# Third expert layer with stationary weights, experts summed in PSUM, the routing weight multiplied into its input

## The chip, the cores and the metric

The kernel runs on one core of a Trainium2 chip. The metric is the device time of one execution in microseconds (us); lower is better. Every engine runs its own instruction list in order, and the engines meet at semaphores.

## The reference

A graph layer over 3125 nodes of 256 features: a normalised input goes through a graph convolution (25,000 edges, both directions, and self loops) and a linear attention block, and then through eight experts. The last part is what the change touches:

```
feat = mean(x, axis=0)                       # one batch, so x itself
w = softmax(feat @ Wr + br)                  # 8 routing weights per node
h = relu(bn(x @ W1[e] + b1[e]))              # every expert, every node
h = relu(bn(h @ W2[e] + b2[e]))
y = h @ Wo[e] + bo[e]
out = sum over e of w[:, e] * y[e]
```

## The kernel before

The 3136 padded nodes are 28 tiles of 112 (`P`); four tiles (`TG`) are a group of 448 nodes (`GN`), and there are seven groups (`NG`). A prologue counts edges, writes a table of scaled node features to DRAM and prepares weights; it ends near 270 us. Then the function `group(g, prepare, ahead)` runs once for each group on each engine. It does the experts of group g and, between them, prepares group q = g + 1: POOL gathers rows of the table (`tile_gathers`, L418, eight indirect DMAs of 128 rows a half tile, two buffers `G`), PE sums them by one-hot matrices (`agg`, L1338) and makes the node features (`mlp`, `project`, `route`). `prepare` is false for the last group, `ahead` for the last two. The order of the work is written out by hand for each engine, as lists of calls with waits on semaphores; `after` is a wait that falls away at zero.

Node features lie transposed (256 features on two times 128 partitions, 448 nodes along the free dimension). Matmuls are in f32r with operands split into a high and a low half, three products each: high by high, high by low, low by high. For expert e, `layer1` (L1411 to L1413) and `layer2` (L1425 to L1431) hold the weights stationary and stream 448 columns; `expert_relu` on ScalarE (L617) evacuates PSUM into `t1` or `t2`, `expert_high` (L627) copies the high half, and `cut_low` on VectorE (L1069) subtracts for the low half. In the loop over experts PE does layer 1 of e + 1, layer 2 of e and layer 3 of e - 1.

`layer3` (L1434 to L1446) before holds the activations stationary, one tile of 112 nodes at a time, and streams 256 weight columns: 24 matmuls for four tiles, into four half banks `YP`. `add_expert` on VectorE (L1161) then reads each from PSUM, multiplies it by the node's routing weight (a scalar per partition) and adds it to `acc`, so 32 such instructions a group. The output bias of a tile is the routing weights times `bo`: `w_transpose` (L1521), a copy (`w_transposed`, L1142), and per tile a plain f32 matmul with `bo4` (`bias`, L1526), to which `add_bias` (L1147) adds the residual `x1` to give `xb`. `router_weights` (L1138) makes `wn` after the last expert addition of the group before. SP stores `acc` (L349) and loads `xg` and the base rows `bs`.

The bank MP that `bias` writes is shared with `project`, so `bias` waits for the previous reader by `mp_free` (`small_bank`, L1461).

Of the kernel before, what the change touches and what calls it, by code (L numbers as in the profile page):

```python
# [41 lines left out]
CONSTS = 16  # L42
# [14 lines left out]
def build(nc, x_d, edges_d, wffn_d, bn_d, wsm_d, col_d, row_d, bo_d, out_d):  # L57
# [10 lines left out]
    cnt_d = nc.dram_tensor("cnt_d", [NP], f32).ap()  # L68

    ctx = ExitStack()  # L70
    with ctx:
# [22 lines left out]
        bo4 = sb("bo4", [32, TG, D], f32)  # L94
# [52 lines left out]
        wst = sb("wst", [128, 3, 2, D], f32, pro)  # L147
        pro.close()
# [9 lines left out]
        acc = sb("acc", [P, TG, D], f32)  # L158
# [13 lines left out]
        wn = sb("wn", [P, TG, EXP], f32)  # L172
        wT = sb("wT", [TG * EXP, P], f32)
        whi = sb("whi", [128, EXP, 3, 2, D], f32r)
        with ExitStack() as raw:
# [13 lines left out]
        YP = [B[4][:P, 0:D], B[4][:P, D:2 * D], B[5][:P, 0:D], B[5][:P, D:2 * D]]  # L189
# [13 lines left out]
            "xs_hi tb_ready tb_out0 tb_out1 tb_out2 tb_out3 tb_out4 tb_out5 tb_out6 own_out win_in idx_ready "  # L203
# [12 lines left out]
            "l1_ps l1_act l1_hi l1_lo l2_ps l2_act l2_hi l2_lo y_ps y_used out_sent"  # L216
# [5 lines left out]
        FROM_ONE = ("l1_act", "l1_lo", "l2_act", "l2_lo", "y_ps", "out_sent")  # L222
# [43 lines left out]

        def a0_count(q):

            return 0 if alone(q) else q * 9 - 1
# [3 lines left out]
        def _(sp):  # L273
# [12 lines left out]
            sp.wait_ge(S["consts"], 1)  # L286
            for t in range(TG):
                sp.dma_start(bo4[EXP * t:EXP * t + EXP, t, :], bo_d).then_inc(S["bo_in"], 16)
            sp.dma_start(wst[:, :, :, :], wffn_d[:, 0, :, :, :]).then_inc(S["w_in0"], 16)

            for i in range(4):
                sp.wait_ge(S["xn_ready"], 7 * i + 7)
                sp.dma_start(self_d.rearrange("(t p) d -> p t d", p=P)[:, 7 * i:7 * i + 7, :],
                             xn[:, 7 * i:7 * i + 7, :]).then_inc(S["own_out"], 16)

# [38 lines left out]
            def group_loads(q, tiles):  # L334

                for t in range(tiles):
                    sp.wait_ge(S["mp_free"], q * 8 + (t + 1))
                    load_base(q * TG + (t + 2), t % 2)

            sp.wait_ge(S["g_ps"], 2)  # L340
            load_xg(1)
            group_loads(0, TG)
            ov = out_d.rearrange("(g t p) d -> g p t d", t=TG, p=P)

            def store(g):

                sp.wait_ge(S["y_used"], (g + 1) * (EXP * TG))
                settle(sp)
                sp.dma_start(ov[ds(g, 1)].rearrange("g p t d -> p (g t) d"), acc[:, :, :]).then_inc(S["out_sent"], 16)  # L349

            with sp.Fori(0, NG - 2) as g:

                sp.wait_ge(S["g_ps"], g * 2 + 4)
                load_xg(g + 2)
                group_loads(g + 1, TG)
                store(g)
            group_loads(NG - 1, 2)
            store(NG - 2)
            store(NG - 1)
            after(sp, "out_sent", NG * 16)  # L360


        @block.gpsimd
        def _(pool):
# [8 lines left out]
            pool.memset(bo4[:, :, :], 0.0).then_inc(S["consts"], 1)  # L373
# [109 lines left out]
        def _(act):  # L483

            act.wait_ge(S["consts"], 2)
# [14 lines left out]

            act.wait_ge(S["bn_v"], 1)
# [163 lines left out]

            def load_weights(e):
# [30 lines left out]
            def group(g, prepare, ahead):  # L697
                q = g + 1
                if prepare:
                    agg_high(q, 0)  # L700
                    mlp(q)
# [38 lines left out]
            with act.Fori(0, NG - 2) as g:  # L740
                group(g, True, True)
            group(NG - 2, True, False)
            group(NG - 1, False, False)


        @block.vector
        def _(dve):
# [49 lines left out]
            dve.wait_ge(S["consts"], 4)  # L797
# [32 lines left out]

            dve.wait_ge(S["wsm_in"], 16)
# [272 lines left out]
            def residual(q, t):  # L1104

                dve.wait_ge(S["mp_ps"], q * 8 + (t + 1))
                dve.tensor_tensor(x1[:, t, :], mp_of(q, t), bs[:, t % 2, 0, :], ALU.add).then_inc(S["mp_free"], 1)
# [27 lines left out]
            def router_weights(q):  # L1135
                dve.wait_ge(S["r_sum"], q * 2 + 2)
                after(dve, "y_used", q * (EXP * TG))
                dve.tensor_tensor(wn[:, :, :], lg2[:, :, :], bc_in(sm[:, :], EXP), ALU.mult).then_inc(S["w_ready"], 1)  # L1138
# [5 lines left out]
            def add_bias(g, t):  # L1144

                dve.wait_ge(S["mp_ps"], g * 8 + (t + 5))
                dve.tensor_tensor(xb[:, t, :], MP, x1[:, t, :], ALU.add).then_inc(S["mp_free"], 1)  # L1147

            def add_expert(g, e):
                for t in range(TG):  # L1150
                    i = g * (EXP * TG) + (e * TG + t)
                    if t % 2 == 0:
                        after(dve, "y_ps", i + 2)
                    if e == 0:

                        dve.wait_ge(S["mp_free"], g * 8 + (t + 5))
                        dve.wait_ge(S["w_ready"], g + 1)
                        after(dve, "out_sent", g * 16)
                    else:
                        dve.wait_ge(S["y_used"], i - 3)  # L1160
                    dve.scalar_tensor_tensor(out=acc[:, t, :], in0=YP[t], scalar=wn[:, t, e:e + 1],  # L1161
                                             in1=xb[:, t, :] if e == 0 else acc[:, t, :],
                                             op0=ALU.mult, op1=ALU.add).then_inc(S["y_used"], 1)


# [26 lines left out]
            def group(g, prepare, ahead):  # L1192
                q = g + 1
                if prepare:
                    agg_cut(q, 0)
                w_transposed(g, int(not prepare))
                if prepare:
                    mlp(q)
                add_bias(g, 0)
                if prepare:  # L1200
                    one_hot(q * TG + 1, 1)
                add_bias(g, 1)
                cut_low("l1", g, 1)
                cut_low("l2", g, 0)
                for e in range(1, EXP - 1):
                    if e == 1:
                        add_bias(g, 2)

# [8 lines left out]
                    if e == 1:  # L1217
                        add_bias(g, 3)
# [4 lines left out]
                    cut_low("l1", g, e + 1)  # L1223
                    if prepare and e in (1, 2, 4):
                        residual(q, e // 2)
                    if prepare and e == 6:
                        scales(q, 3)
                        x2_cut(q, 1)
                    cut_low("l2", g, e)
                    if prepare and e in (1, 3, 5):  # L1230
                        agg_cut(q, e // 2 + 1)
                    add_expert(g, e - 1)
# [5 lines left out]
                if prepare:  # L1238
                    x2_cut(q, 3)
                cut_low("l2", g, EXP - 1)  # L1240
                add_expert(g, EXP - 2)
# [3 lines left out]
                add_expert(g, EXP - 1)  # L1245
                if prepare:
                    router_weights(q)

            with dve.Fori(0, NG - 2) as g:
                group(g, True, True)  # L1250
            group(NG - 2, True, False)
            group(NG - 1, False, False)


        @block.tensor
        def _(pe):
# [136 lines left out]
            pe.wait_ge(S["bo_in"], 16 * TG)  # L1393
# [5 lines left out]

            pe.sem_inc(S["y_ps"], 1)  # L1400
# [33 lines left out]
            def layer3(g, e):  # L1434
# [3 lines left out]
                for t in range(TG):  # L1438
                    w = slice(t * P, t * P + P)
                    if e and t % 2 == 0:  # L1440
                        pe.wait_ge(S["y_used"], m * TG + (t - 2))
                    for k in range(2):
                        pe.matmul(YP[t], h2[:, 0, k, w], whi[:, e, 2, k, :], start=k == 0, stop=False)  # L1443
# [183 lines left out]
```

## Time and profile before

| what | value |
|---|---|
| median of 3 runs | 895.99 us |
| lowest and highest run | 893.14, 900.23 us |
| the profiled execution | its span is 898.4 us; no other time of it is given |
| PE busy in the span | 799.9 us (89%) |
| VectorE, ScalarE, POOL busy | 520.8, 448.4, 518.6 us (58%, 50%, 58%) |

The profile names PE (TensorE matmul), PEld (its weight loads), DVE (VectorE), ACT (ScalarE), POOL (GpSimd) and SP. Lines are those of the kernel before. In a timeline a row has the start, the length, the engine, the line and operation, the tiles written and read, a count where like instructions are merged, and in brackets how long the engine sat idle before and what released it. Matmuls overlap, so the distance between starts tells their pace, not their length.

### The profile page before, as it was taken

The page shows a single profiled execution, that of the slowest core. Times are in us where ns is not written, and L with a number is a line of the kernel's source. Part 1 is how long each engine was busy: PE and PEld are TensorE (multiplying, and loading weights), DVE is VectorE, ACT ScalarE, POOL GpSimd, SP SyncE. Part 2 cuts the span into 40 slices and gives each one's busy share as a digit, 9 for nine tenths or more (in the row PEclk, how much of TensorE's full clock was granted, in tenths as well). Part 3 has the DMA queues.
Part 4 walks back from the last instruction along what each step waited for, and adds up shares of the span by engine and source line. Part 5 has one row for each costly group of instructions (what it writes and reads, how often), then busy time and mean ns, then how long its engine had stood idle before and what let it go on. Part 6 is the DMA issues. An engine that isn't in the chain of part 4 may idle for free.

```text
span 898.4 us, 15106 instructions
## 1 busy us (share of the span) xinstructions
PE 799.9 (89%) x4724; PEld 724.4 (81%) x4724; DVE 520.8 (58%) x1091; ACT 448.4 (50%) x746; POOL 518.6 (58%) x527
## 2 busy tenths in 40 slices
PE   0739199996659999999999999999999999998996
PEld 0739167775648999899989998999999998987995
DVE  4896857774474556455655555455455554554453
ACT  2820734541475645555555555555555555454552
POOL 4370467667637677767767776676777777400000
PEclk9999999997869999999999999999999999999998
DMA  9640455555854333533343334433533333200000
GB/s 231 215 143 1 122 166 169 163 159 176 269 182 124 102 105 106 151 109 105 104 144 114 104 109 137 114 102 100 155 104 109 108 109 99 81 1 22 1 1 21
DMA packets 54276, 104.05 MB, mean 116 GB/s; under 512 B 13767, under 2 KB 36839, under 8 KB 54116
## 3 DMA queue, kind: packets, MB, share of 16 engines
q0 software_dynamic: 23520, 65.17, 25.8%
q1 hardware_dynamic: 25684, 26.54, 9.9%
q10 hardware_dynamic: 5040, 11.93, 3.6%
q8 instruction: 17, 0.28, 0.1%
q14 instruction: 15, 0.12, 0.0%
HBM read 84.32 MB, written 19.28 MB: 115 GB/s over the span
## 4 chain that ended last, share of the span: by engine, by line
PE 82%; DVE 6%; DMA 4%; issue 3%; POOL 2%; ACT 1%; SPq 1%; DVEq 0%; POOLq 0%; ACTq 0%; PEldq 0%
PE bank L1338 11%; PE bank L1443 6%; PE bank L1444 6%; PE bank L1445 6%; PE bank L1411 5%; PE bank L1425 5%; PE bank L1412 5%; PE bank L1413 5%; PE bank L1431 5%; PE bank L1426 5%; PE bank L1261 5%; DMA x_all<-x_in 2%; PE bank L1526 2%; POOL G L418 2%; DVE oneB L779 2%
## 5 line engine op out<-in xcount | busy, mean ns | idle before, releaser
L418 POOL DMA_INDIRECT G<-table_d,idx x448 | 466.0, 1040 | 184.1 <-issue 148.0
L617 ACT ACTIVATE t<-bank,bnbi,bnsc 128x448 f32<-128x448 f32 x224 | 156.1, 722 | 160.5 <-PE bank L1431 81.8
L1069 DVE TENSOR_TENSOR h<-t,h 128x896 fp32r<-128x896 f32 x112 | 121.8, 1092 | 192.0 <-ACT h L627 192.0
L627 ACT ACTIVATE h<-t 128x896 fp32r<-128x896 f32 x112 | 105.6, 949 | 68.0 <-PE bank L1445 67.7
L1443 PE MATMUL bank<-whi,h 128*112 128x256 f32 x448 | 130.4, 291 | 3.8 <-DVE acc L1161 3.8
L1444 PE MATMUL bank<-wlo,h 128*112 128x256 f32 x448 | 129.2, 288 | 0.0
L1445 PE MATMUL bank<-whi,h 128*112 128x256 f32 x448 | 129.0, 288 | 0.0
L1338 PE MATMUL bank<-G,oh 128*112 128x512 f16 x448 | 114.8, 400 | 4.6 <-DMA G<-table_d,idx 4.6
L1338 PEld LDWEIGHTS bank<-G,oh 128*112 128x112 f16 x448 | 100.7, 283 | 8.4 <-DMA G<-table_d,idx 4.9
L1411 PE MATMUL bank<-x2T,whi 128*128 128x448 f32 x224 | 89.9, 401 | 0.9 <-DVE x2T L1101 0.9
L1161 DVE SCALAR_TENSOR_TENSOR acc<-bank,wn,acc 112x256 f32<-112x256 f32 x196 | 81.7, 476 | 10.0 <-PE bank L1445 10.0
L1261 PE MATMUL bank<-oneB,oneA 125*49 125x64 f16 x425 | 49.6, 294 | 41.6 <-DVE oneB L779 41.6
L1443 PEld LDWEIGHTS bank<-whi,h 128*112 128x112 f32 x448 | 81.2, 181 | 4.7 <-issue 4.3
L1425 PE MATMUL bank<-h,whi 128*128 128x448 f32 x224 | 84.1, 375 | 0.0
L1261 PEld LDWEIGHTS bank<-oneB,oneA 125*49 125x49 f16 x425 | 48.9, 177 | 42.1 <-DVE oneB L779 42.1
L1412 PE MATMUL bank<-x2T,whi 128*128 128x448 f32 x224 | 82.8, 370 | 0.0
L1413 PE MATMUL bank<-x2T,wlo 128*128 128x448 f32 x224 | 82.2, 367 | 0.0
L1444 PEld LDWEIGHTS bank<-wlo,h 128*112 128x112 f32 x448 | 81.7, 182 | 0.5
L1426 PE MATMUL bank<-h,wlo 128*128 128x448 f32 x224 | 82.1, 367 | 0.0
L1445 PEld LDWEIGHTS bank<-whi,h 128*112 128x112 f32 x448 | 81.6, 182 | 0.0
L1431 PE MATMUL bank<-h,whi 128*128 128x448 f32 x224 | 54.9, 367 | 0.0
L1425 PEld LDWEIGHTS bank<-h,whi 128*128 128x128 f32 x224 | 42.0, 188 | 8.1 <-issue 4.8
(224 smaller groups left out, 1354.9 us busy)
## 6 DMA issues: line engine op xcount, KB each, us to landing
G<-table_d,idx POOLq DMA_INDIRECT x448
xnT_d<-xT ACTq DMA_DIRECT2D x28, 224.0 KB, 2.2
xg<-xnT_d SPq DMA_DIRECT2D x7, 896.0 KB, 5.3
wraw<-wffn_in ACTq DMA_DIRECT2D x7, 768.0 KB, 7.2
x_all<-x_in SPq DMA_DIRECT2D x4, 784.0 KB, 12.1
self_d<-xn SPq DMA_DIRECT2D x4, 784.0 KB, 7.1
base_d<-x_all POOLq DMA_DIRECT2D x4, 784.0 KB, 5.1
table_d<-tb POOLq DMA_DIRECT2D x14, 224.0 KB, 3.7
```

What stands on the lines that cost most here:

```text
L418: pool.indirect_dma_start(G[:, u, s, :], None, table_d, bass.IndirectOffsetOnAxis(ap=idx[:, k, u * US + s:u * US + s + 1], axis=0),).then_ ...
L617: act.activation(buf[:, c, :], banks[c][:, 0:GN], ACT.Relu, bias=bnbi[:, l, e, c:c + 1], scale=bnsc[:, l, e, c:c + 1]).then_inc(S[name + " ...
L1261: ins = pe.matmul(CNT[:CA, 0:CB], oneA[:, k, :, j], oneB[:, k, :, j], start=first and j == 0, stop=last and j == CH - 1, skip_group_check= ...
L1338: ins = pe.matmul(AGG[:P, :], oh[:, half, :, s], G[:, half, s, :], start=half == 0 and s == 0, stop=half == 1 and s == US - 1)
L1411: pe.matmul(H1P[c][:, 0:GN], whi[:, e, 0, k, w], x2T[:, 0, k, :], start=k == 0, stop=False)
L1412: pe.matmul(H1P[c][:, 0:GN], whi[:, e, 0, k, w], x2T[:, 1, k, :], start=False, stop=False)
L1413: ins = pe.matmul(H1P[c][:, 0:GN], wlo[:, e, 0, k, w], x2T[:, 0, k, :], start=False, stop=k == 1)
L1425: pe.matmul(H2P[c][:, 0:GN], whi[:, e, 1, k, w], h1[:, 0, k, :], start=k == 0, stop=False)
L1426: pe.matmul(H2P[c][:, 0:GN], wlo[:, e, 1, k, w], h1[:, 0, k, :], start=False, stop=False)
L1443: pe.matmul(YP[t], h2[:, 0, k, w], whi[:, e, 2, k, :], start=k == 0, stop=False)
L1444: pe.matmul(YP[t], h2[:, 0, k, w], wlo[:, e, 2, k, :], start=False, stop=False)
L1445: ins = pe.matmul(YP[t], h2[:, 1, k, w], whi[:, e, 2, k, :], start=False, stop=k == 1)
```

## The change

- `layer3` holds the weights stationary and streams the 448 nodes, as the other layers do: 12 matmuls per expert. All eight experts add into the same two PSUM banks (`YP` is now the banks 4 and 5).
- The routing weight goes into the layer's input: `weigh` on VectorE multiplies `t2` by `wb` between relu and high half of layer two, for each expert. `wb` holds one expert's weights on all 128 partitions.
- For that `w_transposed` makes a plain copy, a high and a low half; SP writes them to DRAM (`send_weights`), reads an expert's row back broadcast (`load_weight`, two buffers), and reads 24 rows for the bias (`load_rows`).
- The bias is one pair of matmuls per group (`bias`) that starts the accumulation, from `bos`: high, high and low half of `bo`.
- After the last expert ScalarE and VectorE each evacuate a bank (`y_out`); in the next group PE transposes the result back (`out_transpose`, two for a tile), VectorE adds it to the residual (`out_add`), which `hold` has copied from `x1` to `xb`, and SP stores `xb`. `residual` of the next group's first tile waits for `hold`.
- Gone: `add_expert`, `add_bias`, the bias matmul per tile. `router_weights` no longer waits for expert additions. Group 0 is taken out of the loop.

The core of the diff, first SP:

```diff
+            def send_weights(g, last):
...
+                sp.wait_ge(S["mt_lo"], mt_count(g, W_AT - last) + 1)
...
+                sp.dma_start(wt_d.rearrange("k r n -> r k n"), wT[:, :, :]).then_inc(S["wt_out"], 16)
+                sp.wait_ge(S["wt_out"], g * 16 + 16)
...
+            def group(g, prepare, ahead):
+                q, last = g + 1, int(not prepare)
+                send_weights(g, last)
+                load_weight(g, 0)
+                load_rows(g)
+                if ahead:
+                    sp.wait_ge(S["g_ps"], g * 2 + 4)
+                    load_xg(g + 2)
+                if not isinstance(g, int) or g:
+                    store(g - 1)
+                sp.wait_ge(S["wr_used"], g + 1)
+                load_weight(g, 1)
+                for e in range(EXP - 2):
+                    if prepare and e in (1, 2, 4) and (ahead or e < 4):
+                        next_base(q, e // 2)
+                    sp.wait_ge(S["l2_mul"], g * EXP + (e + 1))
+                    load_weight(g, e + 2)
+                if ahead:
+                    next_base(q, 3)
```

ScalarE (and `y_out(g - 1)` at the start of its `group`):

```diff
             def expert_high(l, g, e):
                 name, buf, hi = (("l1", t1, h1), ("l2", t2, h2))[l]
                 m = g * EXP + e
-                after(act, name + "_act", m * 2 + 2)
                 if l:
-                    after(act, "y_ps", m * TG)
+                    after(act, "l2_mul", m + 1)
+                    after(act, "l3_done", m)
+                else:
+                    after(act, name + "_act", m * 2 + 2)
```

VectorE, functions and the start of its `group`:

```diff
-                dve.tensor_copy(wT[:, :], MT[0:TG * EXP, 0:P]).then_inc(S["mt_lo"], 1)
...
+                dve.tensor_copy(wT[:, 0, :], w)
+                dve.tensor_copy(wT[:, 1, :].bitcast(f32r), w).then_inc(S["wt_hi"], 1)
+                dve.wait_ge(S["wt_hi"], g + 1)
+                dve.tensor_tensor(wT[:, 2, :].bitcast(f32r), w, wT[:, 1, :], ALU.subtract).then_inc(S["mt_lo"], 1)
+
+            def y_out(g):
...
+                dve.tensor_copy(ysb[:, 1, :], YP[1][:, 0:GN]).then_inc(S["y_evac"], 1)
+
+            def out_add(g, t):
...
+                dve.tensor_tensor(xb[:, t, :], out_of(g, t), xb[:, t, :], ALU.add).then_inc(S["mp_free"], 1)
+
+            def hold(g):
...
+                dve.tensor_copy(xb[:, :, :], x1[:, :, :]).then_inc(S["held"], 1)
+
+            def weigh(g, e):
+
+                m = g * EXP + e
+                after(dve, "l2_act", m * 2 + 2)
+                dve.wait_ge(S[f"wb_in{e % 2}"], (g * (EXP // 2) + (e // 2 + 1)) * 16)
+                dve.tensor_tensor(t2[:, :, :], t2[:, :, :], bc_out(wb[:, e % 2, :], 2), ALU.mult)\
+                    .then_inc(S["l2_mul"], 1)
...
+                if sent:
+                    y_out(g - 1)
                 if prepare:
                     agg_cut(q, 0)
                 w_transposed(g, int(not prepare))
+                if sent:
+                    out_add(g - 1, 0)
                 if prepare:
                     mlp(q)
-                add_bias(g, 0)
+                if sent:
+                    out_add(g - 1, 1)
                 if prepare:
                     one_hot(q * TG + 1, 1)
-                add_bias(g, 1)
                 cut_low("l1", g, 1)
+                if sent:
+                    out_add(g - 1, 2)
+                    out_add(g - 1, 3)
+                else:
+                    dve.sem_inc(S["mp_free"], TG)
+                weigh(g, 0)
                 cut_low("l2", g, 0)
```

In VectorE's loop over experts `hold(g)` follows the low half of layer 1 where e is 1, then comes the residual of a tile (e = 1, 2, 4), then `weigh(g, e)`, then the low half of layer 2; `weigh(g, 7)` stands after the last `x2_cut`. PE:

```diff
+                for c in range(2):
+                    w, out = slice(128 * c, 128 * c + 128), YP[c][:, 0:GN]
                     for k in range(2):
...
+                        pe.matmul(out, whi[:, e, 2, k, w], h2[:, 0, k, :], start=False, stop=False)
+                        pe.matmul(out, wlo[:, e, 2, k, w], h2[:, 0, k, :], start=False, stop=False)
+                        ins = pe.matmul(out, whi[:, e, 2, k, w], h2[:, 1, k, :], start=False,
+                                        stop=e == EXP - 1 and k == 1)
+                ins.then_inc(S["l3_done"], 1)
+
+            def bias(g):
+
+                pe.wait_ge(S["wr_in"], g * 32 + 32)
+                after(pe, "y_evac", g * 2)
+                for c in range(2):
+                    ins = pe.matmul(YP[c][:, 0:GN], bos[:, 128 * c:128 * c + 128],
+                                    wb[0:3 * EXP, 1, :].bitcast(f32r), start=True, stop=False)
+                ins.then_inc(S["wr_used"], 1)
...
                 w_transpose(g, last)
+                if sent:
+                    out_transpose(g - 1, 0, last)
                 layer1(g, 1)
-                bias(g, 0, last)
+                if sent:
+                    out_transpose(g - 1, 1, last)
                 layer2(g, 0, prepare)
-                bias(g, 1, last)
+                if sent:
+                    out_transpose(g - 1, 2, last)
+                else:
+                    pe.sem_inc(S["mp_ps"], TG)
                 for e in range(1, EXP - 1):
                     if prepare and e < 6:
                         agg(q * TG + (e + 2) // 2, e % 2)
                     if ahead and e == 6:
                         agg(q * TG + TG, 0)
-                    if e == 1:
-                        bias(g, 2, last)
+                    if e == 1 and sent:
+                        out_transpose(g - 1, 3, last)
                     layer1(g, e + 1)
                     if e == 1:
-                        bias(g, 3, last)
+                        bias(g)
```

## Rows read from the trace of the kernel before

**Rows 1.** Table by group: window: length, busy (instructions) by engine, clock, DMA.

```profile
269.60:363.10 93.50, 93.50 (x558) 87.04 (x558) 52.22 (x110) 49.84 (x76) 69.03 (x68) 0.98 0.39 109
363.10:455.05 91.95, 91.95 (x558) 85.55 (x558) 50.58 (x109) 49.76 (x76) 68.79 (x68) 1.00 0.40 116
455.05:548.48 93.43, 93.43 (x558) 87.02 (x558) 50.61 (x109) 49.75 (x76) 69.47 (x68) 0.98 0.40 116
...
640.41:732.31 91.90, 91.90 (x558) 85.56 (x558) 50.52 (x109) 48.71 (x75) 69.31 (x69) 1.00 0.41 118
```

**Rows 2.** POOL's groups in one group's window: busy, mean | idle before, releaser.

```profile
L418 POOL DMA_INDIRECT G<-table_d,idx x64 | 67.7, 1058 | 22.8 <-issue 18.7 <-PE bank L1338 4.1
L425 POOL COPY idx<-win 128x16 int32 x4 | 1.1, 264 | 0.6 <-PE bank L1338 0.6
```

**Rows 3.** Timeline of PE, layers three and one: start, length, engine, operation.

```profile
442.49 0.37 PE L1467 MATMUL bank<-ident,xn 112*128 112x112 f32 x2
442.68 0.37 PE L1443 MATMUL bank<-whi,h 128*112 128x256 f32 x1
442.88 0.28 PE L1444 MATMUL bank<-wlo,h 128*112 128x256 f32 x1
...
445.61 0.37 PE L1411 MATMUL bank<-x2T,whi 128*128 128x448 f32 x1
...
448.05 0.17 PE L1513 MATMUL bank<-wrs,x2T 128*112 128x8 f32 x1
```

**Rows 4.** Timeline of VectorE and POOL in that group.

```profile
418.07 1.09 DVE L1069 TENSOR_TENSOR h<-t,h 128x896 fp32r<-128x896 f32 x1 [1.16 <-ACT h L627]
418.18 1.82 POOL L418 DMA_INDIRECT G<-table_d,idx  x1 [0.31 <-issue]
...
419.08 1.66 DVE L1161 SCALAR_TENSOR_TENSOR acc<-bank,wn,acc 112x256 f32<-112x256 f32 x4
...
420.30 0.95 POOL L418 DMA_INDIRECT G<-table_d,idx  x1 [0.30 <-issue]
```

**Rows 5.** Timeline of the start of the next group, three engines.

```profile
457.72 0.26 PE L1521 MATMUL bank<-ident,wn 112*32 112x112 f32 x1
...
458.02 0.26 DVE L1142 COPY wT<-bank 32x112 f32<-32x112 f32 x1 [2.80 <-PE bank L1521]
...
461.10 0.42 DVE L1147 TENSOR_TENSOR ags<-bank,x 112x256 f32<-112x256 f32 x1 [0.43 <-PE bank L1526]
...
463.32 1.34 ACT L617 ACTIVATE t<-bank,bnbi,bnsc 128x448 f32<-128x448 f32 x2 [2.11 <-PE bank L1431]
...
463.62 0.68 PE L1526 MATMUL bank<-bo,wT 32*112 32x256 f32 x2
...
464.23 2.09 PE L1338 MATMUL bank<-G,oh 128*112 128x512 f16 x8
...
464.56 1.78 ACT L627 ACTIVATE h<-t 128x896 fp32r<-128x896 f32 x2
465.54 2.10 DVE L1069 TENSOR_TENSOR h<-t,h 128x896 fp32r<-128x896 f32 x2 [0.78 <-ACT h L627]
...
466.25 0.68 PE L1526 MATMUL bank<-bo,wT 32*112 32x256 f32 x2
...
478.04 1.28 ACT L655 ACT_TABLE_LOAD   x1
```

**Rows 6.** Timeline of the last group, its start and its end.

```profile
823.88 0.27 PE L1521 MATMUL bank<-ident,wn 112*32 112x112 f32 x1 [1.26 <-DVE wn L1138]
...
888.32 0.53 PE L1443 MATMUL bank<-whi,h 128*112 128x256 f32 x1 [3.10 <-DVE acc L1161]
...
893.79 0.88 DVE L1161 SCALAR_TENSOR_TENSOR acc<-bank,wn,acc 112x256 f32<-112x256 f32 x2 [1.68 <-PE bank L1445]
```

**Rows 7.** DMA issues: queue, count, size, median us to landing.

```profile
xnT_d<-xT ACTq DMA_DIRECT2D x28, 224.0 KB, 2.2
...
p_rowv<-row_in SPq DMA_DIRECT2D x1, 644.5 KB, 16.1
```

More of the change, by code:

```diff
@@ L332, in _, with store @@
                 load_base(t, t % 2)
[L334 to L338, printed above, removed]
+            ov = out_d.rearrange("(g t p) d -> g p t d", t=TG, p=P)
+            def store(g):
+                sp.wait_ge(S["mp_free"], out_count(g) + TG)
+                settle(sp)
+                sp.dma_start(ov[ds(g, 1)].rearrange("g p t d -> p (g t) d"), xb[:, :, :]).then_inc(S["out_sent"], 16)
@@ L357, in _ @@
[L357 to L360, printed above, removed]
+            for t in range(TG):
+                next_base(0, t)
+            group(0, True, True)
+            with sp.Fori(1, NG - 2) as g:
+                group(g, True, True)
+            group(NG - 2, True, False)
+            group(NG - 1, False, False)
+            for t in range(TG):
+                sp.wait_ge(S["mp_free"], out_count(NG - 1) + (t + 1))
+                sp.dma_start(ov[NG - 1, :, t, :], xb[:, t, :]).then_inc(S["out_sent"], 16)
@@ L363, in _ @@
+            after(sp, "out_sent", (NG - 1 + TG) * 16)
         @block.gpsimd
@@ L738, in group @@
                     softmax(q)
-            with act.Fori(0, NG - 2) as g:
+            group(0, True, True)
+            with act.Fori(1, NG - 2) as g:
                 group(g, True, True)
@@ L1106, in residual @@
                 dve.wait_ge(S["mp_ps"], q * 8 + (t + 1))
+                if t == 0:
+                    after(dve, "held", q)
                 dve.tensor_tensor(x1[:, t, :], mp_of(q, t), bs[:, t % 2, 0, :], ALU.add).then_inc(S["mp_free"], 1)
@@ L1144, in add_bias @@
[L1144 to L1163, printed above, removed]
+                after(dve, "wt_out", g * 16)
@@ L1252, in _ @@
             group(NG - 1, False, False)
+            y_out(NG - 1)
+            for t in range(TG):
+                out_add(NG - 1, t)
         @block.tensor
@@ L1520, in w_transpose, with out_transpose @@
                 small_bank(mt_count(g, W_AT - last), g * 8 + 4)
-                pe.transpose(MT[0:TG * EXP, 0:P], wn[:, :, :].rearrange("p t e -> p (t e)"), ident[:P, :P])\
+                pe.transpose(MT[0:EXP * TG, 0:P], wn[:, :, :].rearrange("p e t -> p (e t)"), ident[:P, :P])\
                     .then_inc(S["mt_ps"], 1)
-            def bias(g, t, last):
-                small_bank(mt_count(g, W_AT - last) + 1, g * 8 + (4 + t))
-                pe.matmul(MP, wT[:, :], bo4[:, t, :], start=True, stop=True).then_inc(S["mp_ps"], 1)
+            def out_transpose(g, t, last):
+                pe.wait_ge(S["y_evac"], g * 2 + 2)
+                if isinstance(g, int) and g == NG - 1:
+                    pe.wait_ge(S["l1_act"], NG * EXP * 2 + 1)
+                    pe.wait_ge(S["l2_act"], NG * EXP * 2 + 1)
+                else:
+                    small_bank(mt_count(g + 1, W_AT - last) + 1, out_count(g) + t)
+                for c in range(2):
+                    ins = pe.transpose(out_of(g, t)[:, 128 * c:128 * c + 128], ysb[:, c, t * P:t * P + P],
+                                       ident[:, :])
+                ins.then_inc(S["mp_ps"], 1)
             agg_transpose(0, 0)
@@ L1587, in group @@
                 layer3(g, EXP - 1)
-            with pe.Fori(0, NG - 2) as g:
+            group(0, True, True)
+            with pe.Fori(1, NG - 2) as g:
                 group(g, True, True)
@@ L1592, in _ @@
             group(NG - 1, False, False)
+            for t in range(TG):
+                out_transpose(NG - 1, t, 1)
 def kernel(**inputs):
```

119 lines of the change are left out of this document (72 added, 47 removed).

## The prediction, made before the changed kernel ran

> **What bounds the kernel now.** I read the table by group first. In each full group PE is busy through the whole window, 91.95 of 91.95 us, with VectorE at about 50 and ScalarE at about 50 [rows 1]. So a group lasts as long as its matmuls; what VectorE loses is worth nothing by itself. Then I read POOL in one group, because the gathers of the next group must keep up: 64 gathers busy 67.7 us, 18.7 us of gaps between them, 1.1 us of index copies, together 87.5, and only 4.7 us in which POOL waited for PE [rows 2]. PE is the bound, but POOL stands 4.5 us behind it. Third came the timelines: of the layers on PE [rows 3], of a gather beside VectorE [rows 4], of the start of a group [rows 5], and of the end [rows 6].
>
> **Layer three.** Before, 24 matmuls of 256 columns; 442.88 to 445.61 are 23 of them, 0.119 each, 2.85 for an expert. Layer one, 12 matmuls of 448 columns, takes 445.61 to 448.05, 2.44 [rows 3]; the new layer three has that shape. It saves 0.41, eight times a group: 3.3.
>
> **Bias and output on PE.** Removed: four biases, 0.61 each (463.62 to 464.23) [rows 5], and about 0.13 for the slower matmul after it, an estimate: 3.0. Added: two matmuls of 448 columns at 0.20, 0.4; eight transposes, a pair at 0.19 plus 0.08 on the next matmul [rows 3], with 128 instead of 112 columns about 0.3 a pair, 1.2. PE without new waits: 91.95 - 3.3 - 3.0 + 1.2 + 0.4 = 87.3.
>
> **New waits on PE.** (a) The first output transpose stands right behind the transpose of the weights and waits for the copy of its result. Before, layer one lay between. That transpose begins at 457.72 and VectorE starts at 458.02, 0.26 for one such copy [rows 5]; now there are three, the last behind a semaphore: 1.1. Queued behind it: layer one of expert 1. (b) The fourth output transpose waits for out_add 2, which stands on VectorE behind the low half of layer one of expert 1. That one is done at 465.54 + 1.05 = 466.6, 3.0 after layer two ended at 463.62; out_add is like the bias addition, 0.42; so 3.5. PE gets there after one transpose (0.3) and the aggregation (464.23 to 466.25), 2.3 [rows 5]. Stall 1.2. (c) At the end of a group the last normalised tile waits on ScalarE behind the high half of layer two, which now waits for the weigh. Bounds 0 and a whole weigh, 1.1; I take 0.7. PE: 87.3 + 3.0 = 90.3.
>
> **The weigh in the chain.** weigh is 128x896 with two SBUF inputs, like the low-half subtraction: 1.09 [rows 4]. It stands between relu and high half of layer two; behind it on VectorE are the low halves, on ScalarE the next expert's relus. relu, high half of layer one, its low half, weigh, high half, low half: about 0.8 + 0.9 + 1.1 + 1.1 + 0.9 + 1.1 = 5.9 after layer two (pairs of 1.34, 1.78 and 2.10 in [rows 5]), and in three of eight steps the residual of a tile as well, some 1.2 (an estimate: one operation of 0.42 and two short ones), 7.1. PE meanwhile has layer three, layer one, layer two and mostly an aggregation, 2.44 x 3 + 1.6 = 8.9. Covered, with 1.8 to spare; uncovered it is 1.1 a step. VectorE sheds 32 expert additions (0.42 each, 1.66 for four, [rows 4]) and four bias additions, 15, and gains eight weighs (8.7), four output additions (1.7), and an evacuation, the hold copy and two small copies, some 2.3 by their sizes: nothing by itself.
>
> **SP and the DRAM trip.** The weights go out and come back broadcast before weigh 0. The nearest rows are 224 KB in 2.2 us and a row of 644.5 KB broadcast in 16.1 us, in the crowded first microseconds [rows 7]. I take 2.5 for each of two hops, nearest in size: weights at hand about 6.5 after 457.72, while weigh 0 cannot run before about 11, behind out_add 3. The weight of expert 1 waits for the bias matmul and stands behind the load of xg and the store, and lands at about 17; its weigh comes at about 20. Cost 0, up to some 5 a group if each hop took 8. A moved store and later loads of base rows wait on SP for nothing PE is near to.
>
> **POOL, where I think it is decided.** A gather that began 0.11 after a low-half subtraction took 1.82 instead of 0.95: it was held until that was over. One that began inside the expert additions, which read PSUM, took 0.95 [rows 4]. In the group the gathers lost 67.7 - 64 x 0.95 = 6.9 so, under 17 such operations of 1.09 (and some short ones): at most 0.4 each [rows 2]. weigh adds eight. What is removed did not hold. One that follows another at once costs less, since a gather slips in between and its successor starts after both; I take 0.33, 2.7, and 0.2 for the hold copy. Bounds: 0, and 0.87 each as in the row shown, 7.0. POOL: 87.5 + 2.9 = 90.4.
>
> The Trainium skill, SBUF — State Buffer, section Who interferes with whom, states that "A DVE instruction with two SBUF inputs contends with a GpSimd instruction that reads SBUF"; the trace agrees, by those 0.87 us. The same section infers that such an operation does not starve descriptor generation; by that alone weigh would cost POOL nothing, and the time would be the first rival's.
>
> **Sum.** PE 90.3 and POOL 90.4, with only two gather buffers between them: where PE's steps between aggregations are uneven, one waits for the other; 0.6 on top, an estimate. Period 91.0 for 91.95. Groups 0 to 4 and the first half of group 5, until the last aggregation: 5.5 x 0.95 = 5.2; two of the five windows took 1.5 more at granted clock 0.98 [rows 1], of which half is now hidden by POOL: 1.5. After the last gather, in group 5, four layers three, 1.6, less 0.4 for (c): 1.2. Last group: at its start evacuation, weights and (b) without the aggregation as cover come to about 1.3 more, although the wait for the router weights (1.26) goes [rows 6]; five steps at 0.41 give 2.0; at the end the last layer three waited 3.10 for the expert sum and then ran 888.3 to 893.8 at matmuls of 0.42, the lower level of the clock (1.2 GHz) [rows 6]. That sum is gone; relu, weigh, high and low halves leave a wait of some 2.2, so it starts about 1.3 earlier, and runs up to 2.5 faster if the clock holds; evacuation, transposes and a smaller store last about what additions and store did (from 893.8 to 898.4). I take 2.3. Together 3.0. Sum: 6.7 + 1.2 + 3.0 = 10.9. The profile gives the execution as its span, 898.4, with nothing stated around it: 887.5. The median of the runs, 896.0, lies 2.4 below that span; so I forecast **885 us** against it.
>
> **Rivals.** 1. The gathers are not held, or the waits (a) to (c) are covered: POOL keeps 87.5, PE comes to about 88. Then 4 x 5.5 + 1.5 + 4.2 = 28: 868. For it: PE without waits is 87.3. Against: the held gathers of [rows 4]; POOL has no more to give.
> 2. Nothing gained in the groups: waits of PE and POOL add instead of overlapping, and the period stays 92. Only the end gains: 892. For it: both are within 0.1 of each other, with two buffers.
> 3. Slower: the ring ScalarE, VectorE, ScalarE sets the pace. Behind weigh ScalarE still has the high half and in three steps a table load of 1.28 for the tile's deviation [rows 5]; relus 2.7, high 0.9, wait for low half, residual and weigh 3.4, high 0.9, then table load, deviation and two evacuations some 2.4 (an estimate): 10.3 a step, against 8.9 to 10.5 of PE. It decides once a step exceeds PE's; at 3 us over in three steps, half of it on top of the 91: 95.5 x 5.5 against 92.5 is +16, less 4: about 908. Against: ScalarE is busy only 50 of 92.
>
> **Chances.** Forecast 0.50, its own range 879 to 891; rival 1 0.20, rival 2 0.16, rival 3 0.14. About 1% can be told from no change, that is 887. Two thirds of the forecast's share and rival 1 make faster 0.53; the rest and rival 2 same 0.33; slower 0.14. Range 868 to 905: from rival 1 to just short of rival 3.
>
> **What would show it.** Right: layer three 12 matmuls in 2.44; a stall of about 1 before the first and fourth output transpose; gathers of 1.2 to 1.9 beside weigh, their busy time in a group near 70.5; POOL no longer waiting for PE, and PE waiting for gathers at times. Wrong: gathers at 67 as before; PE waiting for layer two's low half in every step; a group above 92 or below 89.

## The result and the profile after

Kernel after took 904.65 us (median of 12 runs), kernel before 896.87 beside it: ratio 1.0087, 95% interval 1.0062 to 1.0111. It is slower by 0.9%, where 885 and faster was forecast. The profiled execution of after has a span of 899.6 and is one of its quickest (its runs go from 898.97 to 908.66), so the profile shows less than the whole loss.

First comes the table by group of after (window and its length, busy time and instructions of PE, PE's weight loads, VectorE, ScalarE and POOL, granted clock, DMA share, GB/s). Then come PE's waits from 269 to 790 us (line that waited, what it waited for, us in total, times, longest), the chain by engine, and POOL's groups from 363 to 790 us, 427 us, in before and in after.

```profile
269.20:362.70 93.50, 90.39 (x456) 82.21 (x456) 47.84 (x86) 49.27 (x77) 72.77 (x66) 0.96 0.43 125
362.70:455.20 92.50, 89.94 (x464) 81.75 (x464) 47.89 (x88) 49.45 (x77) 73.02 (x70) 0.98 0.47 138
...
547.00:638.80 91.80, 88.44 (x466) 80.59 (x465) 47.92 (x88) 49.47 (x77) 71.43 (x67) 1.00 0.47 136
638.80:734.90 96.10, 90.71 (x466) 81.33 (x464) 47.90 (x88) 48.78 (x76) 76.22 (x72) 0.98 0.46 134
```

```profile
PE bank L1432 <- DMA G<-table_d,idx: 7.3, 6, 2.4
PE bank L1633 <- DVE ags L1235: 6.4, 5, 1.5
PE bank L1633 <- DVE wT L1221: 3.7, 4, 0.9
PE bank L1567 <- DVE x L1182: 2.2, 6, 0.4
```

```profile
PE 57%; POOL 14%; issue 10%; DVE 8%; DMA 5%; ACT 4%; SPq 0%; POOLq 0%; DVEq 0%; ACTq 0%; PEldq 0%
```

```profile
L418 POOL DMA_INDIRECT G<-table_d,idx x288 | 302.4, 1050 | 106.5 <-issue 91.9 <-PE bank L1338 14.5 <-POOL idx L425 0.2
L425 POOL COPY idx<-win 128x16 int32 (+1 forms) x17 | 4.6, 269 | 2.4 <-PE bank L1338 2.4
```

```profile
L473 POOL DMA_INDIRECT G<-table_d,idx x291 | 324.7, 1116 | 90.5 <-issue 85.7 <-PE bank L1432 2.7 <-POOL idx L480 2.1
L480 POOL COPY idx<-win 128x16 int32 (+1 forms) x17 | 8.2, 480 | 0.1
```

PE lost work, as forecast: about 88.4 busy in a group at full clock instead of 91.95 [rows 1]. The groups did not get shorter by that, because PE now waits, which it did nowhere in these windows before. Two of its waits are those forecast as (a), for `wT`, and (b), for `ags`, both at L1633. The first line is the one that decides: the aggregation (L1432) waits for gathered rows G, and the chain, on which POOL had 2% before, runs over POOL for 14%.

POOL's two lines say why. A pace per 64 gathers comes from them as 64 means, plus the gaps by issue and by idx in proportion, plus four copies. Before: 67.2 + 20.5 + 1.1 = 88.8, and POOL waited for PE another 3.8. After: 71.4 + 19.3 + 1.9 = 92.6, and the wait for PE is down to 0.6. POOL now is the slower of the two, and it waited for PE in only 2.7 of the 427 us, so PE, its clock included, did not set the pace.

Next are the timelines of VectorE, POOL and PE in after, around one such wait. The gathers that PE waits for at 705.80 were issued by 703.7, and their rows are there 2.1 us later; the gather at 702.80 is the last of them, and the two behind it are already of the next unit:

```profile
703.33 1.09 DVE L1142 TENSOR_TENSOR h<-t,h 128x896 fp32r<-128x896 f32 x1 [4.33 <-ACT h L686]
704.34 1.08 DVE L1247 TENSOR_TENSOR t<-t,wb 128x896 f32<-128x896 f32 x1
706.44 1.09 DVE L1142 TENSOR_TENSOR h<-t,h 128x896 fp32r<-128x896 f32 x1 [1.02 <-ACT h L686]
```

```profile
702.80 0.95 POOL L473 DMA_INDIRECT G<-table_d,idx  x1 [0.30 <-issue]
703.75 0.73 POOL L480 COPY idx<-win 128x16 int32 x1
704.64 1.64 POOL L473 DMA_INDIRECT G<-table_d,idx  x1 [0.17 <-POOL idx L480]
706.58 1.79 POOL L473 DMA_INDIRECT G<-table_d,idx  x1 [0.30 <-issue]
```

```profile
703.21 0.36 PE L1567 MATMUL bank<-ident,ag 112*128 112x112 f32 x2
705.80 1.19 PE L1432 MATMUL bank<-G,oh 128*112 128x512 f16 x2 [2.23 <-DMA G<-table_d,idx]
```

weigh (L1247) starts at 704.34; a gather that starts 0.3 later takes 1.64 instead of 0.95. ScalarE's high half lies between weigh and the low half of layer two (L1142), which starts 2.1 after weigh. That is about one held gather and a gap (1.64 + 0.30), so the next gather, 706.58, starts 0.14 behind the low half and is held too. This is no single case: all 88 gathers of the last 44 units that started between 0.08 and 0.95 behind a weigh or a low half ended 0.82 to 0.85 after it, and of the 28 held under a weigh 24 were followed by one held under the low half behind it. So weigh takes more than its own share.

I matched every gather of the last 44 units (a unit is the eight gathers of half a tile) against the VectorE instruction that overlaps it most, and summed what each took beyond 0.953: 33.8 us in before, 59.7 in after, of which 17.0 under weigh and 35.9 under the low halves (23.6 in before). What the low halves gained is all in those of layer two, behind weigh: 29.1, where before had 11.5. The index copies are held as well: 264 ns in [rows 2], 480 on the mean here, and the one at 703.75 ends 0.06 after the low half that started at 703.33.

The Trainium skill, SBUF — State Buffer, section Who interferes with whom, says that for the shared port pair the order of issue decides who blocks. For the gathers the trace agrees: those that start behind the VectorE instruction end after it (704.64 + 1.64 against 704.34 + 1.08), and the one under way when the low half began took its 0.95 (702.80). That a gather which starts first holds VectorE does not show: that low half took 1.09 all the same.

### The profile page after: what moved, and what is told of

It is laid out like the page before. It is cut to its first block, busy times and chain, and to the rows that moved or that the text cites. A ratio compares the mean times of both kernels' runs of the same rounds, so it can differ in the third digit from the quotient of the medians.

```text
span 899.6 us, 13517 instructions
## 1 busy us (share of the span) xinstructions
PE 776.5 (86%) x4066; PEld 689.6 (77%) x4066; DVE 501.3 (56%) x952; ACT 446.5 (50%) x754; POOL 546.9 (61%) x526
## 4 chain that ended last, share of the span: by engine, by line
PE 57%; POOL 14%; issue 10%; DVE 8%; DMA 5%; ACT 4%; SPq 0%; POOLq 0%; DVEq 0%; ACTq 0%; PEldq 0%
POOL G L473 14%; PE bank L1432 8%; PE bank L1355 5%; PE bank L1503 4%; PE bank L1517 4%; PE bank L1504 4%; PE bank L1505 4%; PE bank L1518 4%; PE bank L1533 3%; PE bank L1535 3%; PE bank L1534 3%; PE bank L1523 3%; DMA x_all<-x_in 2%; DMA G<-table_d,idx 2%; ACT h L686 2%
## 5 line engine op out<-in xcount | busy, mean ns | idle before, releaser
L473 POOL DMA_INDIRECT G<-table_d,idx x448 | 491.7, 1098 | 164.9 <-issue 140.4
L1142 DVE TENSOR_TENSOR h<-t,h 128x896 fp32r<-128x896 f32 x112 | 122.4, 1093 | 218.7 <-ACT h L686 218.7
L674 ACT ACTIVATE t<-bank,bnbi,bnsc 128x448 f32<-128x448 f32 x224 | 154.0, 722 | 96.7 <-PE bank L1523 59.2
L1432 PE MATMUL bank<-G,oh 128*112 128x512 f16 x448 | 116.2, 404 | 11.8 <-DMA G<-table_d,idx 11.8
L1432 PEld LDWEIGHTS bank<-G,oh 128*112 128x112 f16 x448 | 101.2, 283 | 16.8 <-DMA G<-table_d,idx 8.1
L1503 PE MATMUL bank<-x2T,whi 128*128 128x448 f32 x224 | 91.3, 408 | 0.9 <-DVE x2T L1174 0.9
L1533 PE MATMUL bank<-h,whi 128*128 128x448 f32 x224 | 85.6, 382 | 3.7 <-DVE h L1142 3.7
L1534 PE MATMUL bank<-h,wlo 128*128 128x448 f32 x224 | 84.0, 375 | 0.0
L1535 PE MATMUL bank<-h,whi 128*128 128x448 f32 x224 | 83.9, 375 | 0.0
L1504 PE MATMUL bank<-x2T,whi 128*128 128x448 f32 x224 | 83.7, 374 | 0.0
L1517 PE MATMUL bank<-h,whi 128*128 128x448 f32 x224 | 83.7, 374 | 0.0
L1518 PE MATMUL bank<-h,wlo 128*128 128x448 f32 x224 | 82.1, 367 | 0.0
L1247 DVE TENSOR_TENSOR t<-t,wb 128x896 f32<-128x896 f32 x56 | 61.1, 1091 | 1.6 <-ACT t L674 1.4
L1523 PE MATMUL bank<-h,whi 128*128 128x448 f32 x224 | 54.8, 366 | 0.0
L1533 PEld LDWEIGHTS bank<-h,whi 128*128 128x128 f32 x224 | 43.2, 193 | 7.7 <-issue 4.4
L1503 PEld LDWEIGHTS bank<-x2T,whi 128*128 128x128 f32 x224 | 43.6, 194 | 4.8 <-DVE x2T L1174 1.2
L1504 PEld LDWEIGHTS bank<-x2T,whi 128*128 128x128 f32 x224 | 43.3, 194 | 4.1
L1535 PEld LDWEIGHTS bank<-h,whi 128*128 128x128 f32 x224 | 43.4, 194 | 4.0
```

The costliest lines, as they stand in the source:

```text
L473: pool.indirect_dma_start(G[:, u, s, :], None, table_d, bass.IndirectOffsetOnAxis(ap=idx[:, k, u * US + s:u * US + s + 1], axis=0),).then_ ...
L674: act.activation(buf[:, c, :], banks[c][:, 0:GN], ACT.Relu, bias=bnbi[:, l, e, c:c + 1], scale=bnsc[:, l, e, c:c + 1]).then_inc(S[name + " ...
L1142: dve.tensor_tensor(hi[:, 1, :, :], buf[:, :, :], hi[:, 0, :, :].bitcast(f32), ALU.subtract)\
L1432: ins = pe.matmul(AGG[:P, :], oh[:, half, :, s], G[:, half, s, :], start=half == 0 and s == 0, stop=half == 1 and s == US - 1)
L1503: pe.matmul(H1P[c][:, 0:GN], whi[:, e, 0, k, w], x2T[:, 0, k, :], start=k == 0, stop=False)
L1504: pe.matmul(H1P[c][:, 0:GN], whi[:, e, 0, k, w], x2T[:, 1, k, :], start=False, stop=False)
```

## The experiments

Theory: the gathers, held by vector instructions with both inputs in SBUF, set the pace of after (theory POOL). Rivals: the ring of ScalarE and VectorE between layers two and three; the transfers of the broadcast weights; TensorE with its new waits alone.

**e_psum: weigh reads PSUM.** The relu stays in its PSUM bank, and layer two of the next expert waits for weigh instead of relu:

```
-act.activation(buf[:, c, :], banks[c][:, 0:GN], ACT.Relu, ...
+act.activation(banks[c][:, 0:GN] if l else buf[:, c, :], banks[c][:, 0:GN], ACT.Relu, ...
-dve.tensor_tensor(t2[:, :, :], t2[:, :, :], bc_out(wb[:, e % 2, :], 2), ALU.mult)
+dve.tensor_tensor(t2[:, 0, :], H2P[0][:, 0:GN], wb[:, e % 2, :], ALU.mult)
+dve.tensor_tensor(t2[:, 1, :], H2P[1][:, 0:GN], wb[:, e % 2, :], ALU.mult)
```

> Kernel after, with the second layer's relu left in its PSUM bank and the routing weight multiplied in from there: two multiplies of 128x448, each with one input in SBUF and one in PSUM, in place of one of 128x896 with both inputs in SBUF. Theory POOL (the pace of the gathers, which vector instructions with two SBUF inputs hold, is the bound): the time that gathers are held beside the multiply falls from 11 us over the last 44 units to under 2, busy time of the gathers in a group falls by 2 us or more from 71.4, and the time falls from 904.7 to 888 to 897, ratio to before 0.99 to 1.00. Rival ring (ScalarE, VectorE, ScalarE between layers two and three sets the pace): two multiplies cost more than one and layer two waits for them too, so the time rises to 906 to 915. Rival transfers (the 14 MB of broadcast weights slow the gathers): nothing it speaks of is changed, 902 to 907.

894.76, ratio to before 0.9988 (0.9961 to 1.0014): 9.9 of after's 904.65 are gone. POOL's group, PE's wait for gathers and VectorE's two multiplies:

```profile
L473 POOL DMA_INDIRECT G<-table_d,idx x290 | 311.8, 1075 | 95.7 <-issue 86.9 <-PE bank L1435 7.5 <-POOL idx L480 1.3
```

```profile
PE bank L1435 <- DMA G<-table_d,idx: 0.5, 1, 0.5
```

```profile
L1249 DVE TENSOR_TENSOR t<-bank,wb 128x448 f32<-128x448 f32 x37 | 22.9, 620 | 1.0
...
L1250 DVE TENSOR_TENSOR t<-bank,wb 128x448 f32<-128x448 f32 x37 | 22.7, 614 | 0.0
```

The gathers are down by 41 ns each, 2.6 in 64, and PE waits for them 0.5 instead of 7.3. By the same match 0.5 us of held time lies under the two multiplies, where 17.0 lay under weigh (the 11 in the expectation was too low), and 21.1 under the low halves of layer two, where 29.1 lay. The two multiplies write as much to SBUF as weigh does, so weigh holds by its second SBUF input and not by its output. The ring is not shorter: 620 + 614 take the place of 1095 (weigh's mean), and from the end of layer two to the end of its low half it is 6.94 in the median of 56 steps in both kernels. By the ring this would not have been faster.

**e_one: a shorter multiply with one SBUF input.** Same tile, place and waits, multiplied by a constant:

```
-dve.tensor_tensor(t2[:, :, :], t2[:, :, :], bc_out(wb[:, e % 2, :], 2), ALU.mult)
+dve.tensor_scalar(t2[:, :, :], t2[:, :, :], 0.125, None, ALU.mult)
```

> Kernel after, whose multiply by the broadcast routing weight is a multiply by a constant (the routing weights are left out of the result): same tile of 128x896, same place and waits, one SBUF input instead of two. Theory POOL: no gather is held beside it any more, gathers of a group fall from about 71 to 69 us, and the time comes down like that of the PSUM version, to 890 to 898. Rival ring: only the duration of the multiply counts; if it stays near 1.1 us the time stays at 901 to 908. Rival transfers: 901 to 908.

892.77, 0.9949 (0.9925 to 0.9972).

```profile
L473 POOL DMA_INDIRECT G<-table_d,idx x289 | 309.2, 1070 | 99.2 <-issue 87.2 <-PE bank L1432 11.5 <-POOL idx L480 0.5
```

```profile
L1247 DVE TENSOR_SCALAR t<-t 128x896 f32<-128x896 f32 x37 | 23.8, 644 | 0.3
```

The time is the one that theory POOL expects, but not the reason: I had expected no held gather beside this multiply, and some are held. Those that start 0.08 to 0.12 behind it take 1.34 to 1.38, and 5.2 us in 15 gathers lay under it by my match. It holds too, but for 644 ns instead of 1095. So this run does not tell one SBUF input from two, and as the ring became shorter too, it does not exclude the ring; e_psum, where the ring did not shrink, does. The Trainium skill counts such a single-input instruction, in its two-port form, among those that can contend with GpSimd (the same page and section). The trace agrees that it holds; in which form it ran no run here shows.

**e_nowb: no broadcast transfers.** The weights go to one partition:

```
-sp.dma_start(wb[:, e % 2, :], ... .to_broadcast([128, GN]))
+sp.dma_start(wb[0:1, e % 2, :], ... .to_broadcast([1, GN]))
```

> Kernel after, whose broadcast loads of the routing weights go to one partition instead of 128 (the other partitions multiply by 1): 56 transfers of 1.8 KB in place of 229 KB. Rival transfers: gathers land sooner and the time falls to 890 to 898. Theory POOL: the multiply holds the gathers as before, their busy time stays near 71 us a group and the time at 900 to 908.

906.83, 1.0112 (1.0078 to 1.0145), the same as after: the transfers cost nothing that can be measured.

**e_half: half of the gathers.** `for s in range(US)` in gather_unit becomes `for s in range(4)` from the fifth tile on, with the counts that agg waits for to match.

> Kernel after, which from the fifth destination tile on gathers 4 of the 8 rows-of-128 of each unit (the other half of the gathered rows is left out; TensorE still multiplies all 8). Theory POOL: with the gathers out of the way TensorE sets the pace with its own work and its new waits, 88.4 + about 2.5 = 91 at most in a group and more likely 89 to 90, so 880 to 890 in all, and no aggregation waits for a gather. Rival ring: the pace stays, 900 to 906. Rival TensorE (its new waits alone make the groups longer than before): 898 or more. Rival transfers goes with theory POOL here.

892.01, 0.9936 (0.9916 to 0.9957). The table by group and PE's waits:

```profile
354.90:447.50 92.60, 90.04 (x465) 81.81 (x465) 47.84 (x88) 49.55 (x77) 35.79 (x36) 0.98 0.31 92
447.50:538.50 91.00, 88.45 (x466) 80.45 (x465) 47.88 (x88) 49.53 (x77) 36.50 (x36) 1.00 0.31 93
...
631.10:723.70 92.60, 90.05 (x466) 81.75 (x464) 47.89 (x88) 48.70 (x76) 36.50 (x36) 0.98 0.30 91
```

```profile
PE bank L1636 <- DVE ags L1235: 6.6, 5, 1.5
PE bank L1636 <- DVE wT L1221: 3.7, 4, 0.9
PE bank L1570 <- DVE x L1182: 2.2, 6, 0.4
```

This is PE's own pace with the change in: no wait for gathers, waits (a) and (b) as in after, 91.0 a group at full clock (91.95 in [rows 1]). So the change without POOL as the bound is worth about 5 us (896.83 beside it), and POOL costs 12.6 (904.65 - 892.01). I had expected 880 to 890: the rival that PE alone is slower than before is wrong, but the gain is under half of the 12 in the middle of my range.

**b_two and b_red: the hold by itself, in kernel before.** 32 extra VectorE instructions a group whose result nobody reads, spread behind the low halves and the expert additions:

```
+dve.tensor_tensor(spare[:, :], flat[:, 0:544], flat[:, 480:1024], ALU.add)   (b_two)
+dve.reduce_sum(spare[:, 0:1], flat[:, 0:544], axis=AX)                       (b_red)
```

> Kernel before, with 32 extra VectorE additions a group of 544 elements a partition, both inputs in SBUF, that nobody waits for. Theory POOL: each holds a gather for 0.1 to 0.2 us on the mean, so gathers in a group are busy 71 to 74 us (67.7 before), the wait of POOL for TensorE (4.1 a group) disappears, and the time rises by 0 to 2% over before; against the next kernel it is slower. Rival transfers or ring: gathers stay at 67 to 68.5 a group and the time within 0.5% of the next kernel.

> The same 32 extra VectorE instructions a group in the kernel before, as sums of 544 elements a partition: one SBUF input each, about the same duration. Theory POOL: gathers stay at 67 to 69 us a group, and the time stays within 0.5% of before (894 to 900). If VectorE's load in itself delays TensorE, both kernels are slower by the same.

926.7, 1.0335 (1.0316 to 1.0353), and 925.55, 1.0313 (1.029 to 1.0337). POOL and VectorE of b_two, then of b_red:

```profile
L419 POOL DMA_INDIRECT G<-table_d,idx x286 | 322.1, 1126 | 97.8 <-issue 85.3 <-PE bank L1352 11.0 <-POOL idx L426 1.5
```

```profile
L1078 DVE TENSOR_TENSOR spare<-wms 128x544 f16<-128x544 f32 x224 | 161.5, 721 | 3.9
```

```profile
L419 POOL DMA_INDIRECT G<-table_d,idx x281 | 284.9, 1014 | 132.7 <-issue 93.4 <-PE bank L1352 39.3
```

```profile
L1078 DVE TENSOR_REDUCE spare<-wms 128x1 f32<-128x544 f32 x224 | 160.2, 715 | 3.9
```

At the same duration the two kernels differ by 112 ns a gather on the mean (7.2 us in 64). By the match over the last 44 units 27.2 us of held time lie under the extra instructions with two SBUF inputs (57 gathers) and 0.7 under those with one (14 gathers). That is 75 ns a gather; the rest is how the kernel's own instructions fall on the gathers. The gathers of b_two were as expected (72.1 in 64), those of b_red shorter (64.9). The times missed both expectations; what came true is the condition set beside that of b_red, that VectorE's load in itself slows both alike. Its 23 us a group delayed PE in both kernels at these places (b_red; in b_two 8.4 and 7.5):

```profile
PE bank L1481 <- DVE x2T L1109: 8.5, 10, 1.3
PE bank L1540 <- DVE ags L1155: 7.4, 6, 1.4
```

PE was then slower than POOL even with the held gathers (in b_two POOL still waited 11.0 for PE), so here the hold costs nothing in time. It costs where POOL is the bound, as in after.

**e_order: waits (a) and (b) removed alone.** The output transposes move, and the four additions go together ahead of the low half of layer one of expert 1:

```
 w_transpose(g, last)
-out_transpose(g - 1, 0, last)
 layer1(g, 1)
-out_transpose(g - 1, 1, last)
-layer2(g, 0, prepare)
+out_transpose(g - 1, 0, last)
+layer2(g, 0, prepare, lambda: out_transpose(g - 1, 1, last))
```

> Kernel after with the four output transposes moved: the first behind layer one of expert 1, the second between the high and low half of layer two of expert 0, the third behind it, the fourth behind the aggregation, and their additions on VectorE ahead of the low half of layer one of expert 1. Waits (a) and (b), 0.9 and 1.3 us a group, should go. Theory POOL: TensorE gains nothing while the gathers set the pace, so 898 to 905, with more waiting of TensorE for gathers. Rival TensorE: 2.2 us in each of six groups, 888 to 893.

909.11, 1.014 (1.0084 to 1.0196), above my range. Once more, beside kernel after:

> The moved transposes alone once more, beside kernel after. If the gathers set the pace and nothing else, both agree within 3 us, near 905. If the earlier 909 was real, moving the transposes shifts VectorE against the gathers so that more of them are held (68.6 us over the last 44 units then, 59.7 in kernel after), and it stays 3 to 6 us above kernel after.

> Kernel after once more, beside the moved transposes on one chip: 902 to 907, profile with gathers of 70 to 73 us a group and TensorE waiting for gathers.

908.36, 1.0135 (1.0099 to 1.0171), and kernel after 906.06, 1.01 (1.0071 to 1.013). The two agree within their intervals. PE's waits, e_order2 and then e_again:

```profile
PE bank L1427 <- DMA G<-table_d,idx: 21.7, 15, 2.7
PE bank L1564 <- DVE x L1182: 2.2, 6, 0.4
```

```profile
PE bank L1432 <- DMA G<-table_d,idx: 10.9, 9, 2.3
PE bank L1633 <- DVE ags L1235: 5.3, 4, 1.5
PE bank L1633 <- DVE wT L1221: 3.7, 4, 0.9
```

The 9.0 us of (a) and (b) are gone, and 10.8 us more of waiting for gathers stand in their place. What PE wins turns into a wait for POOL. Whether the order makes it slower still stays open.

**e_both: moved transposes and weigh from PSUM.**

> The moved transposes and the multiply from PSUM together. Theory POOL: with fewer held gathers TensorE's waits count again, and the two gains add: 880 to 888, ratio to before 0.981 to 0.990, TensorE at about 89 us a group at full clock, POOL at 89 to 90. If POOL stays the bound at its 90 to 91: 889 to 894.

881.3, 0.9842 (0.9811 to 0.9873): faster than both kernels, by 15 us than before. The same reordering that brought nothing alone brings 13.5 once the gathers are not held under weigh.

```profile
538.00:626.30 88.30, 88.00 (x464) 80.48 (x463) 48.38 (x96) 49.22 (x77) 67.59 (x65) 1.00 0.47 138
626.30:718.50 92.20, 89.81 (x466) 81.59 (x465) 48.38 (x96) 48.71 (x76) 72.29 (x72) 0.98 0.48 141
```

```profile
L473 POOL DMA_INDIRECT G<-table_d,idx x285 | 303.4, 1065 | 89.9 <-issue 82.1 <-PE bank L1430 5.6 <-POOL idx L480 2.3
```

```profile
PE bank L1430 <- DMA G<-table_d,idx: 6.0, 4, 2.2
```

PE and POOL are close together again: PE 88.3 in the best group, POOL 68.2 + 19.0 + 2.0 = 89.2 by the row (four copies at 506 ns).

## Why the prediction was wrong

**The step that failed is POOL's period: its base, and the price for weigh.** I put POOL at 87.5 + 2.9 = 90.4 and took 0.33 for a weigh, "since a gather slips in between". It is 92.6. Some 1.3 of the 2.2 was already in the base: [rows 2] are one group, and over 427 us before had 88.8. The rest, 0.9, is held gathers: the next one does not escape, since weigh and the low half behind it stand one held gather apart, and both hold. Weigh's own share was near, 17.0 us under 44 of them, 0.39 each. What I had at nothing is the 17.6 more under the low halves of layer two. Some 8 of them are gone in e_psum, where the multiply holds nothing; why the other 9.6 came stays open. In the held time of the last 44 units (5.5 groups) all this is (59.7 - 33.8) / 5.5 = 4.7 a group, where 2.9 stood, inside the bound of 7.0 that I had kept; shorter gaps between the gathers gave some of it back, and 92.6 - 88.8 = 3.8 remain. So POOL came out 1.6 slower than PE's 91.0, and the order of the two, which I had called a tie, decided the sign.

**The coupling, 0.6, was about right.** PE's steps between aggregations go from 9.3 to 16.4 us in after, the short ones in the middle of a group. A unit of eight gathers there mostly takes 10.7 to 12, and 0.3 to the next, so the lead of some 8 us at the start of a group is used up by the fourth or fifth unit, and PE waits in the middle although the averages are near. From unit 11 to unit 55 after has 93.1 a group (512.0 / 5.5; before 92.2, 507.3 / 5.5). That is 0.5 above POOL's 92.6, where I had 0.6 on top; POOL's 2.2 makes up the whole of the 2.1 that I was off.

The profile of after holds only 1.2 of the 7.8 lost: 2.0 gained before unit 11, 4.7 lost from there to unit 55, 1.5 gained behind it. Kernel after once more (e_again), profiled with a span of 904.9, shows the rest at the same place: 94.0 a group (517.1 / 5.5), and POOL by this line at 93.6 (four copies at 498 ns), with the end as in after.

```profile
L473 POOL DMA_INDIRECT G<-table_d,idx x291 | 328.5, 1129 | 90.6 <-issue 85.4 <-PE bank L1432 2.7 <-POOL idx L480 2.4
```

**PE's part held, term by term.** I summed the distances between the starts of successive matmuls by function, in one group at full clock; a wait counts with the matmul ahead of it:

```
                   before   e_half
layer3              22.90    20.40
bias                 2.44     0.60
out_transpose           -     0.73
w_transpose          0.03     1.19
agg                 13.72    14.85
whole group         91.98    90.97
```

Layer three saves 2.5, where I had 3.3: the 2.44 that I read for twelve matmuls from one instance of layer one was short, the new layer three takes 2.55. The bias saves 1.8 net (I had 2.6). (a) is 1.16 (1.1) and (b), in agg, 1.13 (1.2). (c) does not show (I had 0.7): the transposes of the normalised tiles wait for nothing, and the 0.4 of L1570 lies at an aggregated tile. PE comes to 91.0 where I had 90.3, which alone would have cost 0.7 a group and not the sign.

**The end was worth less.** From the last aggregation to the end: 112.3 before, 110.8 after, so -1.5 where I had 4.2. The last layers three of after:

```profile
886.36 0.44 PE L1533 MATMUL bank<-h,whi 128*128 128x448 f32 x1 [1.39 <-DVE h L1142]
...
891.38 0.44 PE L1533 MATMUL bank<-h,whi 128*128 128x448 f32 x1 [2.32 <-DVE h L1142]
```

The last one waits 2.32, as forecast (2.2); the one before it waits 1.39, which I had not counted. At the start of the last group the output transposes wait 1.31 for the evacuation and, with the aggregations gone, 3.25 for (b), in place of 1.3 and 0.6 before: 2.7 more, where I had 1.3. A matmul of group 5 (L1602) waits 1.78 for `aT`, which I had at nothing. The clock did hold: granted 1.00 from 888 to 894 us, where before had 0.51 (matmuls of 448 columns now start 0.20 apart, those of 256 columns started 0.21 apart).

**The rivals.** The first (PE sets the pace, 868) is what e_half and e_both tried for: with half of the gathers left out PE comes to 91.0, and with the waits moved and weigh from PSUM to 88.3 in its best group, and even then the time is 881. The second (nothing gained in the groups, 892) named the right place, POOL and PE with two buffers, but not that the groups could get longer. The third, slower by the ring (908), came nearest in microseconds with the wrong cause, so that is luck: with a ring of the same length e_psum was faster. The DRAM trip was free, as said (e_nowb). That weigh holds no gather, by which the first rival would have followed, is excluded by the 17.0 us under it, by e_psum, and by b_two against b_red.

## What to carry to other kernels

Where two engines stand within a few per cent of each other, price a change on the second one as carefully as on the first, and over several groups: here TensorE gained 1 us a group and POOL lost 3.8. A vector instruction with two inputs in SBUF held every gather that started 0.08 us or more behind it here, so look also at what the held gather is pushed into. It was cheaper with one of the inputs in PSUM: the same multiply read from PSUM gave back 10 us. Remove a stall only together with the bound behind it: the reordering was worth nothing alone and 13 us once weigh no longer held the gathers.

## What the runs showed that was not expected

VectorE, busy 51 of 92 us in a group of before, had no room for 23 us more: b_two and b_red lost 30 and 29 us, at places where a PE step waits for a chain of short vector work (L1481, L1540 above).

Two waits of PE for gathers were followed by a lower clock. Behind the wait of 2.23 that ended at 705.80 the granted clock went to 0.50 (1.2 GHz) for some 3 us; the windows of 2 us of after show it (the clock is the third number from the right):

```profile
702.00:704.00 2.00, 1.57 (x9) 1.22 (x7) 0.67 (x1) 1.30 (x2) 1.70 (x3) 1.00 0.41 119
704.00:706.00 2.00, 0.20 (x1) 0.23 (x2) 1.43 (x2) 0.54 (x1) 1.83 (x2) 0.93 0.23 66
706.00:708.00 2.00, 2.00 (x5) 1.47 (x6) 1.56 (x3) 0.65 (x2) 1.70 (x2) 0.50 0.50 120
708.00:710.00 2.00, 2.00 (x8) 1.61 (x7) 0.36 (x1) 0.00 (x0) 1.39 (x3) 0.72 0.41 125
```

The other wait, 2.36 until 321.94, was followed by 0.50 from 324 to 326. Such a stretch costs about 1.6 a group, by 92.6 against 91.0 in e_half. It also comes at the start or end of groups without a gather wait (before's windows at 0.98 in [rows 1]; three of four full groups in e_half), so I had no ground to book 1.5 us of it as saved. What sets it off there was not tried.
